# Graph attention on one core: biases folded into the node table, one-hots across rounds, chunks prepared a round ahead, and 28 of 1661 gather tiles fetched by SyncE

### Which function is being tuned?

```python
row, col = src, dst                       # edges
messages = x[col]
g = (messages @ W_gate.T + b_gate)[:, 0]
h = messages @ W_lin.T + b_lin
e = exp(g - segment_max(g, row)[row])
attn = e / (segment_sum(e, row) + 1e-16)[row]
pooled = segment_sum(attn[:, None] * h, row)
y = x + pooled @ W_out.T + b_out
out = (y - mean(y)) / sqrt(var(y) + 1e-5)  # per node
```

### What was edited?

- The output bias goes into the table: bias_row becomes b_out + W_out b_lin and b_gate, split by GpSimd into three bf16 parts that stand on three partitions, and one bf16 matmul with a left side of ones adds them. The sums start from a broadcast of 1e-16 and 1e-16 times b_out in place of 0. The fourteen additions of out_bias to x go. The nodes come in 10 transfers in place of 4.
- In two of three full chunks, tile 32 isn't gathered by GpSimd. SyncE loads the 128 node numbers into registers, 16 at a time, and issues one transfer for each row of 520 bytes.
- A chunk is prepared at the end of the round two before its own, and its numbers are loaded a round earlier.
- The first two batches of one-hots of a round are made while the last two batches of the round before are added.
- Small tiles of the last stage lie in the buffer of the one-hots.

The diff, cut to its core:

```diff
+SP_TILE = 32
+ROW_LOADS = 16
...
-X_PARTS = 4
+X_PARTS = 10
+BIAS_PARTS = 3
...
+def by_sync(c):
+    return c % 3 < 2 and tiles_of(c) == T
...
+            def gather_tile(c):
+                if c >= RING:
+                    sp.wait_ge(tiles_summed, last_use(c - RING))
+                for p in range(0, P, ROW_LOADS):
+                    sp.nop(nofuse=True)
+                    got = nc.values_load_multi_w_load_instructions(
+                        sync_at[c % 2][SP_TILE:SP_TILE + 1, p:p + ROW_LOADS], engines=[ENGINE.SP], min_val=0,
+                        max_val=NODES - 1, skip_runtime_bounds_check_because="a node's number")[1]
+                    for k in range(ROW_LOADS):
+                        sp.dma_start(chunk_rows[c % RING][p + k:p + k + 1, SP_TILE, :],
+                                     table[bass.ds(got[k], 1), :]).then_inc(sync_gathered[sync_set(c)], 16)
+
+            for c in range(CHUNKS):
+                sp.wait_ge(k3_used, c + 1)
+                if c + 2 < CHUNKS:
+                    load_chunk(c + 2)
+                if by_sync(c):
+                    gather_tile(c)
...
+            pool.wait_ge(bias_loaded, 32)
+            pool.wait_ge(bias_copied, 1)
+            pool.tensor_tensor(bias_row[:, 0:FEAT], bias_row[:, 0:FEAT], bias_left[:, 0:FEAT], ALU.add).then_inc(bias_step, 1)
+            steps = 1
+            for k in range(BIAS_PARTS):
+                pool.wait_ge(bias_step, steps)
+                pool.tensor_copy(bias_cut, bias_row[:, :]).then_inc(bias_step, 1)
+                pool.wait_ge(bias_step, steps + 1)
+                pool.tensor_copy(bias_part[:, :], bias_cut).then_inc(bias_step, 1)
+                pool.wait_ge(bias_step, steps + 2)
+                pool.tensor_tensor(bias_row[:, :], bias_row[:, :], bias_part[:, :], ALU.subtract).then_inc(bias_step, 1)
+                pool.tensor_tensor(bias_part[:, :], bias_part[:, :], ident[0:BIAS_PARTS, k:k + 1].to_broadcast([BIAS_PARTS, WIDTH]), ALU.mult).then_inc(bias_step, 1)
+                pool.wait_ge(bias_step, steps + 4)
+                if k == 0:
+                    pool.tensor_copy(bias_sum[:, :], bias_part[:, :]).then_inc(bias_step, 1)
+                else:
+                    pool.tensor_tensor(bias_sum[:, :], bias_sum[:, :], bias_part[:, :], ALU.add).then_inc(bias_step, 1)
+                steps += 5
+            pool.wait_ge(bias_step, steps)
+            pool.tensor_copy(row_bias, bias_sum[:, :].unsqueeze(1).to_broadcast([BIAS_PARTS, TURN, WIDTH]))
+            pool.drain().then_inc(row_bias_ready, 1)
 
             pool.wait_ge(table_stored, 16)
-            pool.memset(sums, 0.0).then_inc(sums_blank, 1)
+            pool.wait_ge(blank_row_ready, 2)
+            pool.tensor_copy(sums.rearrange("p (b w) -> p b w", w=WIDTH),
+                             blank_row[:, :].unsqueeze(1).to_broadcast([P, BLOCKS, WIDTH])).then_inc(sums_blank, 1)
+            pool.wait_ge(sums_blank, 1)
...
+                    if by_sync(c) and t == SP_TILE:
+                        continue
...
-            pool.wait_ge(weights_loaded, 16 * 6)
-            for g in range(GROUPS):
-                pool.wait_ge(x_in[set_of[g]], 16 * (set_of.count(set_of[g]) + (set_of[g] == 2)))
-                pool.tensor_tensor(x_at[g], x_at[g], out_bias[:, :].unsqueeze(1).to_broadcast([P, GB, FEAT]), ALU.add).then_inc(x_biased, 1)
...
+            act.wait_ge(blank_loaded, 16)
+            act.activation(blank_row[:, 1:WIDTH], blank_row[:, 1:WIDTH], ACT.Copy, scale=TINY).then_inc(blank_row_ready, 1)
...
             copy_prep(0)
+            copy_prep(1)
             for c in range(CHUNKS):
-                if c + 1 < CHUNKS:
-                    copy_prep(c + 1)
                 weigh(c)
+                if c + 2 < CHUNKS:
+                    copy_prep(c + 2)
...
-                pe.matmul(bank[2 + b % 2][0:NODE_ROWS, 0:n * WIDTH], lhsT=ones[0:1, 0:NODE_ROWS],
+                pe.matmul(bank[2 + b % 2][0:NODE_ROWS, 0:n * WIDTH], lhsT=ones_bf,
                           rhs=row_bias[:, 0:n, :].rearrange("p n f -> p (n f)"), start=True, stop=False)
...
-                pe.wait_ge(rows_gathered[c % RING], 16 * sum(tiles_of(d) for d in range(c % RING, c + 1, RING)))
+                pe.wait_ge(rows_gathered[c % RING], 16 * sum(tiles_of(d) - by_sync(d) for d in range(c % RING, c + 1, RING)))
+                if by_sync(c):
+                    pe.wait_ge(sync_gathered[sync_set(c)], sync_upto(c))
...
+            sum_ended(0)
             choose_rows(0)
+            turn_prep(1)
             for n in range(ROUNDS):
                 if n + 1 < ROUNDS:
-                    turn_prep(n + 1)
+                    sum_ended(n + 1)
                 if n < CHUNKS:
                     turn_softmax(n)
                 choose_drops(n)
                 if n + 1 < ROUNDS:
                     choose_rows(n + 1)
                 sum_slots(n)
+                if n + 2 < CHUNKS:
+                    turn_prep(n + 2)
...
-            def add_slots(n, at, first_half):
-                end = batches_of(n)
-                for b in range(0, 2) if first_half else range(2, end + 2):
-                    if b < end and b % 2 == 0:
-                        dve.nop(nofuse=True)
-                        at.update(slot_values(n, b))
-                    if b >= 2:
-                        dve.wait_ge(tiles_summed, batches_upto(n) + b - 1)
-                    for u in range(BATCH):
-                        slot = (b % 2) * BATCH + u
-                        if b < end:
-                            ins = spread_slot(n, b * BATCH + u, slot)
-                            if u == BATCH - 1:
-                                ins.then_inc(spread_done, 1)
-                        if b >= 2:
-                            t = (b - 2) * BATCH + u
-                            add_slot(n, t, slot, at[t])
+            def spread_batch(n, b, at, adds=None):
+                if b % 2 == 0:
+                    dve.nop(nofuse=True)
+                    at.update({(n, t): value for t, value in slot_values(n, b).items()})
+                if adds:
+                    dve.wait_ge(tiles_summed, batches_upto(adds[0]) + adds[1] + 1)
+                for u in range(BATCH):
+                    ins = spread_slot(n, b * BATCH + u, (b % 2) * BATCH + u)
+                    if u == BATCH - 1:
+                        ins.then_inc(spread_done, 1)
+                    if adds:
+                        t = adds[1] * BATCH + u
+                        add_slot(adds[0], t, (adds[1] % 2) * BATCH + u, at[adds[0], t])
+
+            def add_batch(n, b, at):
+                dve.wait_ge(tiles_summed, batches_upto(n) + b + 1)
+                for u in range(BATCH):
+                    t = b * BATCH + u
+                    add_slot(n, t, (b % 2) * BATCH + u, at[n, t])
 
             place_slots(0)
             find_places(0)
+            prepare(1)
+            at = {}
+            for b in range(2):
+                spread_batch(0, b, at)
             for n in range(ROUNDS):
-                if n + 1 < CHUNKS:
-                    prepare(n + 1)
+                end = batches_of(n)
                 if n + 1 < ROUNDS:
                     find_ended(n + 1)
-                at = {}
-                add_slots(n, at, True)
                 if n < CHUNKS:
                     softmax(n)
                 if n + 1 < ROUNDS:
@@ -933,15 +1018,21 @@
                 if n < CHUNKS:
                     dve.wait_ge(weights_ready, n + 1)
                 dve.wait_ge(drops_ready, n + 1)
-                add_slots(n, at, False)
-                if n + 1 < ROUNDS:
-                    find_places(n + 1)
+                for b in range(2, end):
+                    spread_batch(n, b, at, (n, b - 2))
+                    if b == PLACES_AT and n + 1 < ROUNDS:
+                        find_places(n + 1)
+                for b in range(2):
+                    if n + 1 < ROUNDS:
+                        spread_batch(n + 1, b, at, (n, end - 2 + b))
+                    else:
+                        add_batch(n, end - 2 + b, at)
+                if n + 2 < CHUNKS:
+                    prepare(n + 2)
```

More of the change, by code:

```diff
@@ L61 @@
 WINDOW = 4
+SP_TILE = 32
+ROW_LOADS = 16
 BATCH = 4
 NB = T // BATCH
+PLACES_AT = 5
 WIDTH = FEAT + 1
@@ L71 @@
 FAR = 1.0e6
+TINY = 1e-16
 GB = 7
@@ L145, in graph_attention @@
         nodes_t = [early_sb(TURN * NODE_ROWS) for k in range(2)]
-        bg = sb("bg", [1, 1])
         iota_i, iota_row = early_sb(P).bitcast(I32), sb("iota_row", [P, P])
@@ L158, in graph_attention @@
         wcg = early_sb(FEAT + 1)
-        out_bias = sb("out_bias", [P, P])
-        row_bias = early_sb(TURN * WIDTH, 1).rearrange("p (n f) -> p n f", f=WIDTH)
+        bias_row = early_sb(WIDTH, BIAS_PARTS)
+        bias_left = early_sb(WIDTH, BIAS_PARTS)
+        bias_part = early_sb(WIDTH, BIAS_PARTS)
+        bias_cut = early_sb(WIDTH, BIAS_PARTS).bitcast(BF16)[:, 0:WIDTH]
+        bias_sum = early_sb(WIDTH, BIAS_PARTS)
```

(80 more changed lines are left out.)

### What did one profiled run look like?

How to read it: one execution, slowest core, us unless ns; L and a number is a source line. 1 busy time by engine, 2 the same in 40 slices (tenths; PEclk the granted TensorE clock), 3 DMA queues, 4 the chain that set the end, 5 groups by cost and what they waited for, 6 DMA issues and landing times.

```text
span 2741.1 us, 27117 instructions
## 1 busy us (share of the span) xinstructions
PE 1201.7 (44%) x5481; PEld 1020.9 (37%) x5481; DVE 1643.3 (60%) x5936; ACT 636.0 (23%) x2103; POOL 1666.9 (61%) x1711
## 2 busy tenths in 40 slices
PE   7942221234435435445354354454453543544460
PEld 4631111234434434334343343343443443434450
DVE  9379998355645645546456455465564564554776
ACT  2221110113213123122131131231321311312206
POOL 0000001777777777777777777777777777777417
PEclk9965555565656656556656566566565665665665
DMA  3020000322222222222222222222222222222203
GB/s 121 1 95 0 0 0 25 80 56 55 55 55 55 56 55 54 56 55 54 56 55 55 55 55 55 55 55 56 55 55 56 55 55 55 55 55 54 62 16 94
DMA packets 87763, 143.50 MB, mean 52 GB/s; under 512 B 28813, under 2 KB 60149, under 8 KB 86981
## 3 DMA queue, kind: packets, MB, share of 16 engines
q0 software_dynamic: 53152, 110.66, 18.7%
q1 hardware_dynamic: 33732, 30.91, 3.4%
q10 hardware_dynamic: 722, 0.20, 0.0%
HBM read 127.83 MB, written 13.83 MB: 52 GB/s over the span
## 4 chain that ended last, share of the span: by engine, by line
POOL 57%; issue 22%; DVE 12%; PE 6%; DMA 1%; ACT 1%; DVEq 0%; SPq 0%; ACTq 0%; POOLq 0%
POOL ring L368 57%; PE bank L512 2%; PE bank L509 2%; DVE rows_b L742 1%; DVE rows_a L741 1%; DVE rows_a L742 1%; DVE rows_b L741 1%; DVE turn_b L742 1%; DVE turn_b L741 1%; DVE turn_a L742 1%; DVE turn_a L741 1%; PE bank L532 1%; PE bank L500 1%; DMA nodes_sb<-in_x 1%; PE bank L602 1%
## 5 line engine op out<-in xcount | busy, mean ns | idle before, releaser
L368 POOL DMA_INDIRECT ring<-node_table,gather_at x1661 | 1574.9, 948 | 762.5 <-issue 506.0
L602 PE MATMUL bank<-ring,spread 128*128 x3520 | 704.4, 372 | 306.1 <-DVE nodes_sb L900 273.9
L602 PEld LDWEIGHTS bank<-ring,spread 128*128 128x128 f32 x3520 | 629.2, 273 | 377.0 <-issue 376.7
L895 DVE TENSOR_SCALAR spread<-iota_row,places 128x128 f32<-128x128 f32 x1760 | 521.5, 314 | 335.6 <-PE bank L602 316.5
L900 DVE SCALAR_TENSOR_TENSOR nodes_sb<-nodes_sb,drops,bank 128x129 f32 x1760 | 612.3, 348 | 80.0 <-PE bank L602 33.2
L451 ACT ACTIVATE ring<-ring,weights 128x129 f32<-128x129 f32 x1664 | 491.6, 391 | 0.0
L865 DVE TENSOR_TENSOR_SCAN run_max<-pen,bank 40x128 f32<-40x128 f32 x42 | 17.3, 412 | 477.1 <-PE bank L554 477.1
L554 PE MATMUL bank<-ident,ring 128*40 128x128 f32 x42 | 16.1, 384 | 460.3 <-DMA ring<-node_table,gather_at 460.3
L434 ACT ACTIVATE gather_at<-bank 128x40 int32<-128x40 f32 x42 | 8.5, 203 | 767.0 <-PE bank L542 767.0
L446 ACT ACTIVATE weights<-bank 128x40 f32<-128x40 f32 x42 | 8.5, 203 | 760.2 <-PE bank L566 760.2
L554 PEld LDWEIGHTS bank<-ident,ring 128*40 128x40 f32 x42 | 5.0, 119 | 465.3 <-issue 465.2
(11 more groups left out here) (144 smaller groups left out, 1388.6 us busy)
## 6 DMA issues: line engine op xcount, KB each, us to landing
ring<-node_table,gather_at POOLq DMA_INDIRECT x1661
node_table<-ring SPq DMA_DIRECT2D x1, 6347.7 KB
nodes_sb<-in_x SPq DMA_DIRECT2D x4, 1562.5 KB
ring<-in_x SPq DMA_DIRECT2D x9, 448.0 KB, 5.6
out<-ring SPq DMA_DIRECT2D x9, 448.0 KB
k<-sorted_keys SPq DMA_DIRECT2D x126, 20.0 KB
rows_a<-in_x SPq DMA_DIRECT2D x2, 448.0 KB, 4.7
rows_b<-in_x SPq DMA_DIRECT2D x2, 448.0 KB, 7.0
```

The lines of the kernel that those rows point to most:

```text
L368: pool.indirect_dma_start(out=chunk_rows[c % RING][:, t, :], out_offset=None, in_=table[:, :], in_offset=bass.IndirectOffsetOnAxis(ap=gath ...
L602: last = pe.matmul(tile_ps(slot), lhsT=spread[:, slot, :], rhs=ring[:, bass.ds(got[slot], WIDTH)], start=True, stop=True)
L895: return dve.tensor_scalar(spread[:, slot, :], iota_row[:, :], places[n % 2][:, t:t + 1], None, ALU.is_equal)
```

### What were the times without the change?

| what | value |
|---|---|
| time, median of 3 | 2741.77 us |
| profiled execution | 2743.51 us |
| its span in the trace | 2741.1 us |
| TensorE busy | 1201.7 us (44%) |
| VectorE busy | 1643.3 us (60%) |
| ScalarE busy | 636.0 us (23%) |
| GpSimd busy | 1666.9 us (61%) |
| mean granted clock of TensorE | 0.621 |

### Faster or slower?

New time over old: 1.065, so slower.

The changed kernel took 2921.65 us (median of 8 runs, 2919.13 to 2923.66) against 2742.15 us before in the same session. The ratio is 1.065, interval 1.0642 to 1.0666: about 180 us slower, outside the range of the forecast and on the other side of no change.

The account below looks back on a forecast made before the run. The prediction took GpSimd's gathers to bound the edge loop, with the sort's wait ahead and the out_bias additions at the end also costing time: 2742 - 35 - 40 - 24 - 5 = 2638 us, range 2605 to 2700.

Parts of the forecast that it names:

- The gain off GpSimd: Edge loop, bound by GpSimd's gathers: giving SyncE 28 tiles takes 28 x 1.25 = 35 us off.
- The start: Node mixing ahead of the sort: bf16 bias rows replace a two-pass f32 bias matmul in 34 batches, saving 40 us.
- The larger fill of the sums: Ahead of the loop: together with small bias steps on GpSimd, it may delay the sort by a few us.
- The end: Last rounds and after: GpSimd's out_bias additions go, 24 us; one-hots ready across rounds save perhaps 5 more.
- The step that failed: Edge loop: SyncE's two tiles and VectorE's 38.6 us chain fit three chunks of about 147 us, limit 0.42 us a row.
- The rival named beforehand: Edge loop: at 0.5 us a row SyncE makes each of 14 pairs lack 19 us, about 2870 us; chance of slower 0.12.

### Why was the prediction wrong?

The main cause: SyncE needs 62.4 us to issue the 128 one-row transfers of a tile, 0.488 us a row. Two such tiles, the landing of the last rows, VectorE's round behind them and the preparation of the next chunk form a ring of waits of 166 us for three chunks, where GpSimd's gathers need 147. The ring sets the pace of the loop 14 times over, and GpSimd, which was to be relieved, waits 273.8 us for gather lists. With half as many transfers in the same tiles, which leaves out every second row of them, the kernel took 2636.4 us; as changed it took 2921.7, and with all tiles on GpSimd 2670.5.

- **The gain off GpSimd (35 us forecast).** Right as a term. With tiles that SyncE could issue in time (36.4 us each), the kernel was 34 us faster than with all tiles on GpSimd, 2636.4 against 2670.5.
- **The start (40 us forecast).** Right in size, but in part by luck. The first gather moved from 466.7 to 422.5 us, 44 us. The forecast counted only the bias matmul that each of 34 batches of the node mixing begins with. That gave about 1.1 us a batch, 36 in all. TensorE's clock, which the forecast did not count, rose within the node mixing and gave another 1.2 us a batch (last section). So the table was stored from 74.9 us on instead of 149.5, VectorE's wait of 59.8 us went altogether, and since VectorE came to that point 3 us later than before, beside GpSimd's bias steps, it resumed the sort 56.5 us earlier. The larger fill of the sums took 10.5 us of that back. An estimate from these numbers for the bias matmul without the clock is 36 - 10.5, some 26 us.
- **The larger fill of the sums (forecast as a delay of a few us).** Right in kind, larger in size. GpSimd's copy of 11.06 us held one VectorE instruction for 11.22 us that takes 0.69 elsewhere. Beside the memset of before, 10.6 us, no VectorE instruction took more than 0.69. The Trainium skill, page "SBUF — State Buffer", section "SBUF: two separate sides", says that a VectorE instruction with two SBUF inputs and a GpSimd instruction that reads SBUF share a pair of ports, and that whichever starts first keeps the pair for its whole length while the other waits. The trace agrees: the copy began at 125.38 us and VectorE's instruction, a TENSOR_TENSOR with two inputs, at 125.78.
- **The end (29 us forecast: 24 for the additions of b_out, 5 for one-hots across rounds).** Right in sum. With all tiles on GpSimd, from the last gather's end to the last stage took 98 us against 128 before. The two parts were not run apart.
- **The step that failed: that SyncE keeps up.** The prediction worked out the limit, about 0.42 us a row for two tiles and VectorE's chain to fit into three chunks, and gave the time if a row took 0.5 us. But it took the likeliest row to be under the limit from 0.34 us, the cost of a plain small transfer before, and left register loads and addresses as "on top" without a number. They measured 0.066 us (two register instructions) and 0.077 (a sixteenth of a 1.23 us load). 0.34 + 0.066 + 0.077 is 0.483, over the limit, and 0.488 was measured. That the two agree so closely is partly luck: the issue of a row took 0.225, and 0.12 of gaps made up the rest. But a term that decided the sign stood in the sum at zero.
- **The rival named beforehand is what happened**, and a chance of 0.12 for it was far too small. Its size was nearly right too: 19 us a turn of three chunks was forecast at 0.5 us a row, and 166.1 - 147 is 19 at the measured 0.488. Its time was not: 14 x 19 is some 270 us, which on top of the 2638 forecast gives about 2908, where the prediction wrote 2870. The late first tile was not in it: SyncE starts it 18 us after GpSimd's first gather, which cost 20 us of wait where it stands alone.

That it is a ring and not only SyncE's rate was shown by spacing the tiles. With a tile in every second chunk SyncE was free of row transfers for 39 us in each 101.6, and the kernel was still 56 us slower than with none (2726.8 against 2670.5). With one in every third chunk, where no SyncE tile hangs on a round that waited for one, GpSimd waited once, 20 us at the start, and the kernel took 2673.8 us.

The Trainium skill, page "DMA: Bandwidth & Descriptors", section "Issuing engines are not separate DMA queues", says that starting transfers on several engines only saves the sequencer time to initiate them, "which is usually small relative to the DMA itself". Here the row transfers are 520 bytes each and in this kernel that time decides: the same tiles with half the issues ran 285 us faster.

Not tried: preparing a chunk three rounds ahead, starting the first tile before the loads ahead of it, or sharing the issues with ScalarE's queue. Whether they would open the ring at 128 transfers a tile stays open.

### What carries over to other kernels?

When work moves to an idle engine, add up every instruction that its program issues for one unit, register loads and address arithmetic included, before comparing with the time that it has. Then look at what starts that work: if its start hangs on a stage that waits for its end, the time that counts is the whole ring, and an engine that is free 39 us in each 101.6, as SyncE was with a tile in every second chunk, can still set the pace. Here moving 28 of 1661 gathers, worth 34 us, cost 251 us net.

### Not expected of the hardware

The node mixing sped up by more than its bias matmul. The bf16 matmul took 0.37 us, where the two f32 passes before took 1.65 together; but the six f32 matmuls behind it, unchanged, went from 1.66 us to 0.93, and a batch from 3.79 to 1.48. The profile gives TensorE's granted clock as 1.00, the level of 2.4 GHz, for both stretches (24 to 148 us before, 28 to 74 after). That number is not a measurement all through: the trace's first clock record begins at 152.6 us before and at 28.2 us after, and a stretch without a record is counted as 1.00. The speed of like matmuls shows the level. Before the change, fourteen f32 matmuls of 128x128 ahead of the first record and within it:

```profile
149.48 3.24 PE L532 MATMUL bank<-ident,rows_a 128*128 128x128 f32 x14 [0.37 <-ACT ring L417]
153.47 1.81 PE L532 MATMUL bank<-ident,turn_b 128*128 128x128 f32 x14 [0.74 <-DVE turn_b L742]
...
176.91 3.54 PE L532 MATMUL bank<-ident,turn_a 128*128 128x128 f32 x14 [1.12 <-DVE turn_a L742]
```

At 176.91 the record says 0.50, the level of 1.2 GHz; 3.24 us ahead of the first record is near that, and 1.81 is the speed at a recorded 1.00. After the change, the six matmuls of the first three batches, with the first record between the second and the third:

```profile
23.86 1.65 PE L581 MATMUL bank<-ring 128*125 128x129 f32 x6
...
26.58 1.66 PE L581 MATMUL bank<-ring 128*125 128x129 f32 x6
...
28.84 0.92 PE L581 MATMUL bank<-ring 128*125 128x129 f32 x6
```

With all tiles on GpSimd the first record begins at 35.9 us, and there the six took 1.65 or 1.66 in five batches and 0.92 in the next, at 36.58. So the node mixing before ran at the lower level to its end, and after the change only its first batches did. Those are 2.7 us apart: of the 2.3 us that a batch lost, 1.1 is the bias matmul and 1.2 the clock. Before the clock rose, TensorE had run two batches back to back after the change; before the change it had run all 34, with the one-row f32 bias matmul in each, and the clock rose only in the transposes behind them. Whether that matmul kept the clock down was not tried.
